# The quantised MLP of a vision tower: six tiles written out, input quantised per tile on GpSimd

### What does this kernel compute?

```python
def round_pass(x): return x + stop_gradient(round(x) - x)
def _quant_act(x, alpha_a):
    a = alpha_a.mean()
    return round_pass(clip(x / a, -8, 7))
def _quant_w(w, alpha_w):
    return round_pass(clip(w / alpha_w[:, None], -8, 7))

xq  = _quant_act(x0, alpha_a1)
wq1 = _quant_w(w1, alpha_w1)
x1  = einsum('bsd,hd->bsh', xq, wq1) * alpha_w1 * alpha_a1.mean() + b1
x1  = clip(gelu(x1, approximate=False), -10, 10)
hq  = _quant_act(x1, alpha_a2)
wq2 = _quant_w(w2, alpha_w2)
x2  = einsum('bsh,dh->bsd', hq, wq2) * alpha_w2 * alpha_a2.mean() + b2
```

### What was edited?

The loop is written out for six tiles, with `t % 2` and `index % UP` as plain numbers. `xs`, `xq`, `g`, `gq` and `y` hold two tiles each, `gs` is gone, and `up_ps` has four banks instead of two.

- POOL quantises the input, tile by tile, in three instructions over 96 x 2 x 344 (scale and clip above; clip below and add the rounding constant; subtract it). It starts when DVE has the step of the activations (`step_ready`), and for tile t >= 2 it also waits until PE has finished the first layer of tile t - 2 (`up_done`).
- DVE waits for the means first, makes the step and the scales, then `w1` (`w1_ready`), then `w2` (`w2_ready`), and then for each tile the four quantising instructions (in place in `g`), and behind them the addition of the tile before.
- PE makes the first layer of tile 0, and then for each tile t the first layer of tile t + 1 and the second layer of tile t. Group `index` waits for the Gelu of group `index` - 4.
- ACT makes the Gelus of tile 0, and then for each tile t the Gelus of tile t + 1 and the copies of tile t.
- The stage has 17 semaphores that the next block clears, where it had 12.

The diff, cut to what orders the work:

```diff
-        xs = st.sb("xs", [HALF, 2, T])
-        xq = st.sb("xq", [HALF, 2, T], BF16)
-        g = st.sb("g", [128, K, TILE])
-        gs = st.sb("gs", [128, K, TILE])
-        gq = st.sb("gq", [128, K, TILE], BF16)
-        y = st.sb("y", [HALF, 2, TILE])
+        xs = st.sb("xs", [HALF, 2, 2, TILE])
+        xq = st.sb("xq", [HALF, 2, 2, TILE], BF16)
+        g = st.sb("g", [128, 2, K, TILE])
+        gq = st.sb("gq", [128, 2, K, TILE], BF16)
+        y = st.sb("y", [HALF, 2, 2, TILE])
...
-        up_ps = st.ps("up_ps", [128, 2, 512])
+        up_ps = st.ps("up_ps", [128, UP, 512])
...
             def _(pool):
-                pool.memset(ones[:], 1.0).then_inc(ones_ready, 1)
+                pool.memset(ones[:], 1.0).then_inc(sem["ones_ready"], 1)
+                pool.wait_ge(sem["step_ready"], 1)
+                for t in range(TILES):
+                    if t >= 2:
+                        pool.wait_ge(sem["up_done"], (t - 1) * K)
+                    pool.tensor_scalar(xs[:, t % 2], xn[:, :, cols(t)], inv_a[0:HALF, 0:1], HIGH, ALU.mult,
+                                       ALU.min).then_inc(sem["xs_step"], 1)
+                    pool.wait_ge(sem["xs_step"], 2 * t + 1)
+                    pool.tensor_scalar(xs[:, t % 2], xs[:, t % 2], LOW, ROUND, ALU.max, ALU.add).then_inc(
+                        sem["xs_step"], 1)
+                    pool.wait_ge(sem["xs_step"], 2 * t + 2)
+                    pool.tensor_scalar(xq[:, t % 2], xs[:, t % 2], ROUND, None, ALU.subtract).then_inc(
+                        sem["xq_ready"], 1)
...
+                def up(t):
+                    pe.wait_ge(sem["xq_ready"], t + 1)
                     for k in range(K):
-                        if not first or k >= 2:
-                            pe.wait_ge(g_ready, t * K + k - 1)
+                        index = t * K + k
+                        if index >= UP:
+                            pe.wait_ge(sem["g_ready"], index - UP + 1)
...
+                pe.wait_ge(sem["w1_ready"], 1)
+                up(0)
+                for t in range(TILES):
+                    if t + 1 < TILES:
+                        up(t + 1)
+                    if t == 0:
+                        pe.wait_ge(sem["w2_ready"], 1)
+                    down(t)
...
+                gelu(0)
+                for t in range(TILES):
+                    if t + 1 < TILES:
+                        gelu(t + 1)
+                    copy_out(t)
...
+                dve.wait_ge(sem["mean_done"], 1)
                 link(dve.tensor_scalar(step_a[:, 0:1], mean_ps[:, 0:1], 1.0 / D, None, ALU.mult))
                 link(dve.tensor_scalar(step_a[:, 1:2], mean_ps[:, 1:2], 1.0 / HID, None, ALU.mult))
                 link(dve.reciprocal(inv_a[:], step_a[:]))
-                link(dve.tensor_scalar(scale1[:], hid_cols[:, 0], step_a[:, 0:1], None, ALU.mult))
-                link(dve.tensor_scalar(scale2[:], out_cols[:, 0], step_a[0:HALF, 1:2], None, ALU.mult))
-                link(dve.tensor_scalar(xs[:], xn[:], inv_a[0:HALF, 0:1], None, ALU.mult))
-                quantise(xq[:], xs[:])
-                dve.nop().then_inc(ready, 1)
+                dve.nop().then_inc(sem["step_ready"], 1)
+                dve.wait_ge(loaded, 128)
...
+                link(dve.reciprocal(inv_w1[:], step_w1[:]))
+                link(dve.tensor_tensor(w1[:], w1[:], inv_w1[:].unsqueeze(1).broadcast_to([HALF, 2, HID]), ALU.mult))
+                quantise(w1q[:], w1[:])
+                dve.nop().then_inc(sem["w1_ready"], 1)
...
+                for t in range(TILES):
+                    quantise_hidden(t)
+                    if t:
+                        add_tile(t - 1)
+                add_tile(TILES - 1)
```

More of the change, by code:

```diff
@@ L2138, in quantised_mlp, with cols @@
         mean_ps = st.ps("mean_ps", [128, 2])
-        up_ps = st.ps("up_ps", [128, 2, 512])
+        up_ps = st.ps("up_ps", [128, UP, 512])
         y_ps = st.ps("y_ps", [HALF, 2, 512])
[L2141 to L2151, removed]
+        names = ("ones_ready mean_done chain step_ready w2_ready w1_ready scales_ready xs_step xq_ready up_done "
+                 "g_ready g_step gq_ready down_done y_ready h_ready").split()
+        sem = {n: st.sem(n) for n in names}
+        def cols(t):
+            return slice(t * TILE, (t + 1) * TILE)
         with st.block() as block:
@@ L2173, in step @@
                         for j in range(2):
[L2174 to L2179, removed]
+                            mm = pe.matmul(up_ps[:, index % UP, 0:TILE], w1q[:, j, k * 128:(k + 1) * 128],
+                                           xq[:, t % 2, j, :], start=(j == 0), stop=(j == 1))
@@ L2183, in step @@
                                            start=(k == 0), stop=(k == K - 1))
-                    mm.then_inc(down_done, 1)
-                steps(pe, TILES, step)
+                    mm.then_inc(sem["down_done"], 1)
+                pe.wait_ge(sem["w1_ready"], 1)
[6 more added lines that the diff above has]
+                    down(t)
@@ L2188, in _, with gelu @@
             @block.scalar
             def _(act):
[L2190 to L2194, removed]
+                act.wait_ge(sem["scales_ready"], 2)
+                def gelu(t):
+                    if t >= 2:
+                        act.wait_ge(sem["gq_ready"], t - 1)
                     for k in range(K):
[L2196 to L2201, removed]
-                    for m in range(2):
-                        act.activation(y[:, m, :], y_ps[:, m, 0:TILE], ACT.Identity, bias=out_cols[:, 1, m:m + 1],
-                                       scale=scale2[:, m:m + 1]).then_inc(y_ready, 1)
@@ L2206, in _, with copy_out @@
-                steps(act, TILES, step)
+                        index = t * K + k
+                        act.wait_ge(sem["up_done"], index + 1)
+                        act.activation(g[:, t % 2, k, :], up_ps[:, index % UP, 0:TILE], ACT.Gelu,
+                                       bias=hid_cols[:, 1, k:k + 1], scale=scale1[:, k:k + 1]).then_inc(
+                                           sem["g_ready"], 1)
+                def copy_out(t):
+                    act.wait_ge(sem["down_done"], t + 1)
+                    if t >= 2:
+                        act.wait_ge(sem["h_ready"], t - 1)
+                    for m in range(2):
+                        act.activation(y[:, t % 2, m, :], y_ps[:, m, 0:TILE], ACT.Identity, bias=out_cols[:, 1, m:m + 1],
+                                       scale=scale2[:, m:m + 1]).then_inc(sem["y_ready"], 1)
@@ L2213, in link @@
                     count[0] += 1
[L2214 to L2215 removed]
+                    ins.then_inc(sem["chain"], 1)
+                    dve.wait_ge(sem["chain"], count[0])
                 def quantise(out, scaled):
@@ L2254, in _ @@
-                steps(dve, TILES, step)
+                dve.nop().then_inc(sem["step_ready"], 1)
+                dve.wait_ge(loaded, 128)
+                dve.tensor_scalar(scale1[:], hid_cols[:, 0], step_a[:, 0:1], None, ALU.mult).then_inc(
+                    sem["scales_ready"], 1)
+                dve.tensor_scalar(scale2[:], out_cols[:, 0], step_a[0:HALF, 1:2], None, ALU.mult).then_inc(
+                    sem["scales_ready"], 1)
+                link(dve.reciprocal(inv_w1[:], step_w1[:]))
```

56 lines of the change are left out of this document (29 added, 27 removed).

### What does the profiler show before the change?

One profiled execution on the slowest core, in us unless ns is written; L12 is line 12 of the kernel. 1 busy time (PEld: TensorE's weight loads), 2 busy tenths in 40 slices (PEclk: granted clock), 3 DMA queues, 4 the chain that ended last, 5 costly groups with the idle time before them and its releaser, 6 DMA issues. The chain is left out here.

```text
span 2739.8 us, 32201 instructions
## 1 busy us (share of the span) xinstructions
PE 2190.7 (80%) x10180; PEld 1528.7 (56%) x10180; DVE 1463.0 (53%) x2352; ACT 1036.7 (38%) x2345; POOL 1140.2 (42%) x903
## 2 busy tenths in 40 slices
PE   7895639766889898888867479869996999836996
PEld 5564327543556555555535258645674667635774
DVE  6465314352898998989985445441144246531222
ACT  3212113215777878777742323221121024311120
POOL 1200555433888888888862010022043145222111
PEclk9795669956999999999995559869895989857997
DMA  7003123330111111111100000030122000141112
GB/s 258 11 1 77 52 75 112 100 101 32 47 48 38 41 47 47 47 47 48 47 16 24 0 11 1 22 81 25 32 72 61 1 1 1 37 133 50 33 34 77
DMA packets 73271, 136.46 MB, mean 50 GB/s; under 512 B 12809, under 2 KB 60057, under 8 KB 68182
## 3 DMA queue, kind: packets, MB, share of 16 engines
q1 hardware_dynamic: 59030, 108.90, 13.3%
q0 software_dynamic: 14080, 25.53, 2.8%
HBM read 91.14 MB, written 46.28 MB: 50 GB/s over the span
## 5 line engine op out<-in xcount | busy, mean ns | idle before, releaser
L1728 POOL TENSOR_TENSOR mamba_seen<-mamba_state,mamba_c_all 128x774 f32<-128x774 f32 x256 | 440.8, 1737 | 106.0 <-DVE mamba_state L2015 102.3
L2015 DVE TENSOR_TENSOR_SCAN mamba_state<-mamba_decay,mamba_inject_ps 128x774 f32<-128x774 f32 x256 | 450.2, 1759 | 20.0 <-ACT mamba_decay L1929 20.0
L1803 PE MATMUL mamba_y_ps<-mamba_seen,bimamba_ident 128*128 128x387 f32 x1024 | 376.4, 490 | 4.1 <-POOL mamba_seen L1728 3.9
L1929 ACT ACTIVATE mamba_decay<-mamba_dt,mamba_A 128x256 f32<-128x256 f32 x768 | 329.6, 499 | 8.2 <-DVE mamba_state L2015 7.8
L2001 DVE TENSOR_TENSOR mamba_inject_ps<-mamba_dtu,mamba_b_ps 128x774 f32<-128x774 f32 x256 | 248.1, 969 | 106.2 <-PE mamba_b_ps L1789 62.1
L1803 PEld LDWEIGHTS mamba_y_ps<-mamba_seen,bimamba_ident 128*128 128x128 f32 x1024 | 176.5, 192 | 94.8 <-POOL mamba_seen L1728 7.2
L2648 POOL TENSOR_TENSOR collab_keys<-collab_k_all,collab_mixing 108x1548 f32<-108x1548 f32 (+1 forms) x32 | 89.8, 2826 | 139.7 <-issue 82.3
L1364 DVE COPY geluexp_mlp_turned<-geluexp_mlp_turned_ps 128x768 f32<-128x768 f32 x40 | 38.3, 957 | 175.6 <-PE geluexp_mlp_turned_ps L1288 175.6
L1246 POOL DMA_INDIRECT geluexp_z<-geluexp_mlp_sent_rows,geluexp_mlp_rows x40 | 38.9, 972 | 189.9 <-DVE geluexp_mlp_sent_rows L1372 180.0
L1279 PE MATMUL geluexp_mlp_hid_ps<-geluexp_up,geluexp_mlp_xt 96*128 x320 | 112.5, 495 | 0.1
L1246 POOL DMA_INDIRECT grouped_z<-grouped_mlp_sent_rows,grouped_mlp_rows x80 | 77.8, 972 | 77.7 <-DVE grouped_mlp_sent_rows L1372 51.9
(11 more groups left out here) (659 smaller groups left out, 4763.9 us busy)
## 6 DMA issues: line engine op xcount, KB each, us to landing
mamba_c_all<-mamba_c SPq DMA_DIRECT2D x32, 1032.0 KB, 5.5
grouped_xs<-embed_empty SPq DMA_DIRECT2D x1, 7760.0 KB, 28.1
grouped_mlp_rows<-grouped_xs SPq DMA_DIRECT2D x20, 388.0 KB
grouped_x_tok<-grouped_z SPq DMA_DIRECT2D x16, 384.0 KB, 6.9
geluexp_up<-in_geluexp_up SPq DMA_DIRECT2D x1, 4608.0 KB, 25.9
geluexp_down<-in_geluexp_down SPq DMA_DIRECT2D x1, 4608.0 KB, 36.4
shared_xs<-embed_empty SPq DMA_DIRECT2D x1, 3880.0 KB, 35.0
geluexp_xs<-embed_empty SPq DMA_DIRECT2D x1, 3880.0 KB, 41.2
```

The costliest lines, as they stand in the source:

```text
L1728: pool.tensor_tensor(seen[:, s % SEEN_BUFS].rearrange("p (c n) -> p c n", c=IC), state[:, s % STATE_BUFS].rearrange("p (c n) -> p c n", c=IC),
L1803: mm = pe.matmul(y_ps[:, i, 0:PART], ident[:], seen[:, s % SEEN_BUFS, i * PART:(i + 1) * PART], start=False, stop=(n == STATES - 1))
L1929: ins = act.activation(decay[:, buf, c, :, a:b], by_item(dt[:, t % 2])[:, c, :, a:b], ACT.Exp, scale=A[:, back(t), c, n:n + 1])
L2015: dve.tensor_tensor_scan(flat[0], flat[1], flat[2], 0.0, ALU.mult, ALU.add).then_inc(sem["scanned"], 1)
```

### How long did it take before?

| | us |
|---|---|
| median of 3 runs | 2749.89 |
| lowest and highest run | 2745.36, 2759.47 |
| the profiled execution, its own time | 2742.02 |
| its span, first to last instruction | 2739.8 |
| mean granted TensorE clock | 0.848 |

### What did the forecast say?

DVE was taken to bound the preparation and a relay the tiles; -44.2 us undisturbed, +5.9 start collisions, +16.5 tile collisions and +0.3 semaphores gave -21.5, from 2749.9 to 2728.4 us, range 2706 to 2752.

### Did it help?

The edit saved 1.0% of the run time.

Run against each other on one chip, the kernel before had a median of 2747.62 us and the changed one of 2719.01 (four runs each): 28.6 us less, a ratio of 0.9896 with a 95% interval of 0.9866 to 0.9927. The forecast was 21.5 us less.

A forecast was written before the change was run, and what follows sets the result against it.

The forecast's parts named there:

- likeliest case: Whole kernel: POOL instructions at 1.5 to 2.5 us each, giving 2722 to 2736 us; chance 0.55.
- What bounds the kernel before: Stage before: preparation (21.78 us) bound by DVE, tiles (85.42 us) by a relay between engines, 13.5 us a tile.
- Undisturbed tiles: Tiles if POOL and DVE didn't disturb each other: lead 5.7, DVE 35.5, tail 5.9 us.
- The clock: PE in the tiles: a granted clock staying at 0.50 would give back 6.5 us; bounds 0 to 6.5.
- The start: Preparation: PE would start 6.0 us earlier, but 5.9 of collisions between POOL and DVE take the gain back.
- POOL's price alone: Each POOL scalar instruction of 96 x 688: 2.0 us, ends 1.06 and 4.0.
- One waits for the whole of the other: POOL beside DVE: each POOL instruction meeting a busy DVE costs DVE 1.65 us; ten in the tiles, 16.5.
- Who is last: Tiles: DVE is the longest engine, 6.05 us a tile undisturbed, with POOL's 6.2 just behind.
- the two operations: Rival: two operations cost POOL twice, 3.3 us on the mean, making POOL last; 2747 us, chance 0.24.
- POOL setting the pace: Rival: all three POOL instructions of a tile at 4.5 us, 17.6 us slower, 2768; chance 0.11.
- Semaphores: Head of the next block: five more semaphores to clear cost 0.3 us.
- The signs named in advance: Profile after: POOL about 2.0 us alone, early quantising 2.5 to 3, PE's start near 1515, stage end near 1579.

The follow-up runs named there:

- bulk_dve: Changed kernel's pipeline, buffers and banks, but the whole input quantised at once by DVE in the preparation as before; stage 69.55 us, median 2706.17 (0.9823).
- pool_only: Kernel before with its relay kept, input quantised per tile by POOL and the new preparation order; stage 105.32 us against 106.01, median 2747.37 (0.999).
- the probes: Kernel before with unread extra POOL instructions of several forms and sizes beside DVE's quantising; at 688 one-operation scalar, DVE's 1.24 us becomes 1.66, POOL's 1.92 becomes 3.49.

### Why was the prediction right, and where it wasn't?

The sign was right, and the time (2719.0) lies in the range given, 2706 to 2752, and 3 us below the likeliest case's own, 2722 to 2736. But two steps of the sum were wrong: what POOL's instructions cost DVE, and which engine is last. From the memset of `ones`, PE starts at 15.77 where the sum has 20.6 (14.68 and 5.9 of collisions), and the tiles take 62.8 where it has 63.6 (47.1 and 16.5). That the tiles agree is luck: DVE lost 6.9 us there, and the rest is waiting for POOL, for which the sum has nothing.

**What bounds the kernel before: right.** The relay was the bound of the tiles. Taking it away alone is worth 36.5 us (`bulk_dve`), and handing the input to POOL without that next to nothing (0.7 of the stage in `pool_only`).

**Undisturbed tiles: right within 1.6.** 47.1 by the sum, 48.7 measured where POOL does nothing; the 3.8 that DVE waits there for Gelus are not in the sum. The clock, for which 0 to 6.5 were kept as bounds, rose in after too (granted 0.66 over the tiles, 0.60 before); in the last 14.6 us it was 0.62, and the last tile's chain of 14.67 was paid in full, but as a relay behind POOL. PE, busy 24.79 of 42.60 us while POOL ran, set no pace.

**The start: half wrong.** The prediction gave all of 6.0 us back to collisions; 4.9 were kept (15.77 against 20.67). That the reciprocal of `w1` and POOL don't hold each other was right: 4.94 us beside POOL, 4.95 in the earlier trace rows, and POOL's three beside it 2.60, 2.52 and 1.94. What stands beside POOL's scalar instructions is held for little: the multiplication of `w1` took 1.92 against 1.75, the clip behind it 1.48 against 0.96, the one caught scale 0.73 against 0.23. The undisturbed 1509.3 would be 14.68 from `ones`, so the collisions cost 1.1 us, not 5.9.

**POOL's price alone: a term a little too small.** 2.0 forecast; 1.92 with one operation and 2.50 with two, 2.31 on the mean of a tile's three. Both lie between the ends that were kept (1.06 and 4.0).

**"One waits for the whole of the other": the step that failed.** It was read from the earlier trace rows, a two-input form against a two-input one, and a long memset, and carried over to two scalar forms, for which no row of before stood. The runs show that it holds for the add (DVE 2.55), and for memsets and copies too, which cost DVE their own time less 0.1 to 0.4 (0.42 for 0.67 and 0.76, 0.9 to 1.1 for 1.24). It doesn't hold for this pair: DVE loses 0.42 for an instruction, not 1.65, and POOL loses more. In after's own row a DVE instruction that began 0.06 behind POOL's at 1545.63 ended at 1547.47, while POOL's ended at 1548.14: it didn't wait for the whole of it. The Trainium skill (SBUF — State Buffer, Who interferes with whom) states the full block for a GpSimd instruction against a DVE scalar form that uses two ports; the probes agree with it at 1376 elements and for the two-input add and disagree at 344 and 688, and there the measurement decides.

In the tiles this means: the twenty-four quantising instructions take 36.9 us (the four rows of DVE above) instead of 30.0, so DVE is held by 6.9, not 16.5. But the waiting that DVE is spared falls on POOL: its eighteen instructions would take 12 x 2.50 + 6 x 1.92 = 41.5 alone, took 56.8, and with 1.6 of gaps run from 1513.95 to 1572.32. The stage is that chain: 5.49 from `ones` to POOL's first instruction, 58.37 of POOL, 14.67 of the last tile, 78.53 together.

**Who is last: wrong.** The forecast made DVE the chain, with POOL just behind. It is POOL, as in the rivals of the two operations and of POOL setting the pace, at a lower price than either asked for. Those rivals priced POOL's waiting for DVE, at 18; the sum put it at nothing. Their formula with the measured price, 1500.1 + 41.5 + 1.4 + 18 + 17.7 = 1578.7, lands near the forecast's 1579: that POOL's chain comes out so close to DVE's is chance. Measured, in before's time, is 1586.99 - 13.84 = 1573.15. The rest is POOL's waiting (15.3 instead of 18) and the tail (14.67 instead of 17.7).

**Semaphores: right.** The next block's first work on POOL stands 1.44 behind the end of the stage (1588.43 less 1586.99), and 1.12 in before (1601.75 less 1600.63): 0.3, as forecast. The order of PE and ACT cost nothing that shows behind POOL; where DVE is the longest, in `bulk_dve`, DVE's 3.8 us of waiting for Gelus are what the forecast had at nothing.

**The signs named in advance.** POOL's instructions were to stand with about 2.0 alone and 2.8 to 3 beside DVE (1.94 to 2.60 for tile 0's, beside DVE's reciprocal, and 2.5 to 4.46 in the tiles); the quantising of the last tile with 1.24 (1.24 to 1.29); PE's start near 1515, for which after has 1510.4 in before's time. And the sign that was to prove the mechanism wrong, quantising instructions that keep their 1.24, came halfway, at 1.3 to 1.6, together with the one for the price, POOL last and PE waiting for it. They were listed as two faults, and they are one: what one engine doesn't pay, the other does.

### What carries over to other kernels?

Where a relay of engines bounds a stage, let the tiles overlap first and look at who is last then: here that was the whole gain, 36.5 us, and the work moved to GpSimd took 9.0 of it back (69.55 to 78.53). Work handed to a second engine that meets the first at the same memory should be priced as a pair, in a run, with the very forms and sizes: here the rows of another form gave the wrong engine as the one that pays. And three dependent instructions a tile on a slow engine make a chain of their own, even where that engine was idle: 1.67 us on one engine were about 10 on the other.

### What did the runs show of the hardware?

Prices of POOL's forms on 96 partitions, alone and beside DVE's scalar instruction of 128x2064 (1.24 us alone), from the two probes:

| POOL's instruction | alone, us | beside DVE | DVE beside it |
|---|---|---|---|
| add of two, 688 | not seen | 2.61 to 2.67 | 2.55 |
| scalar, one operation, 344 | 1.06 | 2.85 | 1.38 |
| scalar, one operation, 688 | 1.92 | 3.42 to 3.49 | 1.66 |
| scalar, two operations, 688 | 2.50 | 3.39 to 3.57 | 1.66 to 1.74 |
| scalar, one operation, 1376 | not seen | 4.65 to 4.73 | 4.59 |
| copy, 688 | 0.76 | 1.75 to 1.82 | 1.67 |
| copy, 344 | 0.47 | 1.47 to 1.54 | 1.38 |
| memset, 688 | 0.67 | 1.75 | 1.66 |
| memset, 1376 | 1.24 | 2.33 | 2.23 to 2.36 |

I had not expected that DVE's loss is the same beside a memset, a copy and a scalar instruction of 688 elements (0.42 us), though these take 0.67, 0.76 and 1.92 alone; that a one-operation scalar instruction costs POOL 2.5 times a copy of the same size; that beside a busy DVE a scalar instruction of 688 takes POOL the same 3.4 to 3.6 with one operation or two; and that at 1376 elements DVE waits for the end of POOL's instruction. Where between 688 and 1376 it turns, and why, was not tried.
